# Scan decays from running sums spread through DRAM, the skip term folded into the weight matrix

### Which function is being tuned?

```python
proj = x @ W_in.T                                  # z, xBC, dt_raw
xc = silu(conv4(xBC));  x_ssm, B_ssm, C_ssm = split(xc)       # 4 heads of 128, state 64
dt = softplus(dt_raw + dt_bias)
A = -exp(A_log)
xd = x_ssm * dt[..., None]
A_cs = cumsum(dt * A)                              # in a chunk
Lmat = exp(segsum(dt * A))                         # exp(A_cs[q] - A_cs[k]), q >= k
Y_diag = einsum('bcqgn,bckgn,bghcqk,bckghp->bcqghp', C, B, Lmat, xd)
states = einsum('bckgn,bghck,bckghp->bcghnp', B, exp(A_cs[-1] - A_cs), xd)
prev = scan(carry * exp(A_cs[-1]) + states)
Y_off = einsum('bcqgn,bcghnp,bghcq->bcqghp', C, prev, exp(A_cs))
y = Y_diag + Y_off + x_ssm * D[:, None]
y = y * rsqrt(mean(y * y) + EPS)
x = x + (y * silu(z)) @ W_out.T
x = x + experts(layernorm(x))                      # grouped top-6 of 64, and a shared expert
```

### What does the change do?

The running sums of `dt * A` are made for all four tiles of a sequence by one product (`cs`), transposed by another (`cst`), stored in DRAM and loaded back so that every partition holds them (`csb`). ScalarE makes the decays from them: the difference as a Relu with the sum as its bias, the exponential, and a scaling by `dt` head by head; x is copied without a scale. The diagonal matrix of D is added to the weight matrix `Wt` on GpSimd, in place of a product on TensorE. C is multiplied by its decays on GpSimd, already transposed, in place of a scaling on VectorE, a transpose and a copy. The bank of `bSEG` becomes a third bank of `bR`. The diff, cut to its core:

```diff
@@ -46,9 +46,11 @@
 SLOTS = [("ssq", "C"), ("sel", "D"), ("out0", "C"), ("out1", "C"), ("m8", "A"), ("dt", "A"),
-         ("m4", "A"), ("router", "C"), ("m5", "A"), ("m6", "A"), ("gate", "C"), ("up", "C"), ("m7", "A"),
-         ("m0", "A"), ("m1", "A"), ("down0", "C"), ("down1", "C"), ("m2", "A"), ("m3", "A")]
-BANK = {name: n % 2 for n, (name, _) in enumerate(SLOTS)}
+         ("m4", "A"), ("router", "C"), ("m5", "A"), ("cs", "A"), ("m6", "A"), ("cst", "A"),
+         ("gate", "C"), ("up", "C"), ("m7", "A"), ("m0", "A"), ("m1", "A"), ("down0", "C"),
+         ("down1", "C"), ("m2", "A"), ("m3", "A")]
+RBANKS = 3
-        dth = sb("dth", [P, 2, TILES * H])
-        dA = sb("dA", [P, 2, TILES * H])
-        datri = sb("datri", [P, 2, H, P])
+        dA = sb("dA", [P, TILES * H])
+        csc = sb("csc", [P, 2, TILES * H])
+        crow = zrow[0:TILES * H, 0:P]
+        csb = sb("csb", [P, TILES, H, P])
...
-        sm = sb("sm", [P, 2, P + 6])
...
+                    sp.wait_ge(cst_ready, at(s - 2, 3, 2))
                 sp.dma_start(ct0[:, par], xc[N:2 * N, par, 4, :]).then_inc(ct_moved, 16)
+                sp.wait_ge(crow_ready, at(s, 1))
+                sp.dma_start(cs_rows[par], crow).then_inc(crow_stored, 16)
+                sp.wait_ge(crow_stored, 16 * (s + 1))
+                for j in range(TILES):
+                    if not isinstance(s, int) or s > 0:
+                        sp.wait_ge(gap_ready, at(s - 1, TILES, j))
+                    src = cs_rows[par, j * H:(j + 1) * H, :].rearrange("(o h) q -> o h q", o=1)
+                    sp.dma_start(csb[:, j], src.to_broadcast([P, H, P])).then_inc(csb_loaded[j], 16)
             def load_residual(s):
...
             def front(s, par, j):
-                b = j % 2
...
-                pe.wait_ge(datri_ready, at(s, TILES, j))
-                mm(bSEG[:], strict[:], datri[:, b].rearrange("p h q -> p (h q)"),
-                   start=True, stop=True).then_inc(seg_ready, 1)
                 mm(bSM[:, 0:P], xc[0:N, par, 4, tile], ct0[:, par, tile], start=True, stop=True)
-                tr(bSM[:, P:2 * P], xc[:, par, 4, tile], ident[:])
-                dcol = dA[:, par, j * H:(j + 1) * H]
-                last = mm(bSM[:, 2 * P:2 * P + H], tri[:], dcol, start=True, stop=True)
-                for hl in range(2):
-                    last = mm(bSM[hl * N:(hl + 1) * N, 2 * P + H:2 * P + H + 2], ones[:, 0:N],
-                              dcol.rearrange("p (a b) -> p a b", b=2)[:, :, hl], start=True, stop=True)
-                last.then_inc(small_ready, 1)
+                tr(bSM[:, P:2 * P], xc[:, par, 4, tile], ident[:]).then_inc(small_ready, 1)
...
             def back(s, par, j):
...
                 pe.wait_ge(w_ready, at(s, TILES, j))
                 if j > 0:
-                    pe.wait_ge(cst_copied, at(s, TILES - 1, j - 1))
+                    pe.wait_ge(s_ready, at(s, 3, j - 1))
+                    pe.wait_ge(cst_ready, at(s, 3, j - 1))
                 for h in range(H):
                     a, hl = divmod(h, 2)
-                    mm(bY[:, h * P:(h + 1) * P], dskip_diag[:, h], xc[:, par, h, tile], start=True, stop=False)
-                    last = mm(bY[:, h * P:(h + 1) * P], xd[:, b, h], Wt[:, b, h], start=False, stop=(j == 0))
+                    last = mm(bY[:, h * P:(h + 1) * P], xd[:, b, h], Wt[:, b, h], start=True, stop=(j == 0))
                     if j > 0:
                         last = mm(bY[:, h * P:(h + 1) * P], S[:, b, a], csT[:, b, h], start=False, stop=True)
...
                         pe.wait_ge(skip_made, 1)
-                if name == "dt":
+                if name == "cs":
+                    pe.wait_ge(dt_ready, at(s, 1))
+                    last = mm(dst[:, 0:TILES * H], tri[:], dA[:], start=True, stop=True)
+                elif name == "cst":
+                    pe.wait_ge(csc_ready, at(s, 1))
...
-                fill("m8", "dt")
-                if hasB:
-                    turn_c(it, 1)
-                fill("m4", "LN2a")
+                fill("m8", "dt", "m4", "LN2a")
...
-                fill("router", "m5")
-                if hasB:
-                    turn_c(it, 2)
-                fill("m6")
+                fill("router", "m5", "cs", "m6", "cst")
...
+            def copy_sums(s, spar):
+                act.wait_ge(projA_ready, at(s, len(A_SLOTS), A_SLOTS.index("cs")))
+                fn(csc[:, spar], bR[BANK["cs"]][:, 0:TILES * H], ACT.Copy).then_inc(csc_ready, 1)
+            def copy_row(s):
+                act.wait_ge(projA_ready, at(s, len(A_SLOTS), A_SLOTS.index("cst")))
...
+                fn(crow, bR[BANK["cst"]][0:TILES * H, 0:P], ACT.Copy).then_inc(crow_ready, 1)
+            def decay(s, par, j):
+                act.wait_ge(csb_loaded[j], 16 * (s + 1))
+                act.wait_ge(csc_ready, at(s, 1))
...
+                    for hl in range(2):
+                        r = slice(hl * N, (hl + 1) * N)
+                        last = fn(ecp[r, b], csb[r, j].rearrange("p (a h) q -> p a h q", h=2)[:, :, hl], ACT.Exp)
+                    last.then_inc(ecp_ready, 1)
+                for h in range(H):
+                    last = fn(Ex[:, b, h], csb[:, j, h], ACT.Relu, bias=csc[:, par, j * H + h:j * H + h + 1], scale=-1.0)
+                last.then_inc(gap_ready, 1)
+                act.wait_ge(gap_ready, at(s, TILES, j))
+                flat = Ex[:, b].rearrange("p h q -> p (h q)")
+                fn(flat, flat, ACT.Exp, scale=-1.0).then_inc(exp_ready, 1)
+                act.wait_ge(exp_ready, at(s, TILES, j))
+                for h in range(H):
+                    last = fn(Ex[:, b, h], Ex[:, b, h], ACT.Copy, scale=dts[:, par, j * H + h:j * H + h + 1])
+                last.then_inc(ex_ready, 1)
+            def copy_x(s, j):
...
-                for h in range(H):
-                    last = fn(xd[:, j % 2, h], bXT[:, h * HD:(h + 1) * HD], ACT.Copy,
-                              scale=dth[:, par, j * H + h:j * H + h + 1])
-                last.then_inc(xd_ready, 1)
+                fn(xd[:, j % 2].rearrange("p h q -> p (h q)"), bXT[:], ACT.Copy).then_inc(xd_ready, 1)
...
             def iteration(it, par, hasA, hasB, hasC, before):
                 a, c = it + 1, it - 1
                 if hasB:
-                    scale_x(it, par, 0)
-                    seg_exp(it, 0)
+                    copy_x(it, 0)
                 if hasA:
                     ln1_out(a, 1 - par)
                 if isinstance(it, int) and it == -1:
                     act.wait_ge(w_loaded, 16 * 12)
                     fn(abc[:], abc[:], ACT.Exp).then_inc(abc_exp, 1)
+                if hasB:
+                    decay(it, par, 1)
                 if hasA:
                     copy_in(a, 0)
                     copy_in(a, 1)
...
                     square(it, 0)
-                    scale_x(it, par, 1)
-                    seg_exp(it, 1)
+                    copy_x(it, 1)
                 if hasA:
                     tap(a, 0)
                     dt_exp(a)
                 if hasB:
-                    copy_c(it, 1)
+                    decay(it, par, 2)
                 if hasA:
...
                     tap(a, 1)
...
                 if hasA:
                     tap(a, 2)
-                if hasB:
-                    copy_c(it, 2)
+                    copy_sums(a, 1 - par)
+                if hasB:
+                    decay(it, par, 3)
                 if hasA:
                     tap(a, 3)
+                    copy_row(a)
                     conv_tanh(a, 2)
...
                     z_tanh(a, 1)
                     z_tanh(a, 2)
                     z_tanh(a, 3)
+                    decay(a, 1 - par, 0)
...
-                   ALU.mult).then_inc(w_ready, 1)
+                   ALU.mult).then_inc(w_step, 1)
+                pool.wait_ge(w_step, at(s, TILES, j))
+                tt(Wt[:, b], Wt[:, b], dskip_diag[:], ALU.add).then_inc(w_ready, 1)
+            def decayed_c(s, par, j):
+                b = j % 2
...
+                pool.wait_ge(w_ready, at(s, TILES, j - 1))
+                for hl in range(2):
+                    r = slice(hl * N, (hl + 1) * N)
+                    c = ct0[:, par, tile] if hl == 0 else xc[N:P, par, 4, tile]
+                    last = tt(csT[r, b].rearrange("p (a h) q -> p a h q", h=2)[:, :, hl], ecp[r, b],
+                              c.rearrange("p (o q) -> p o q", o=1).to_broadcast([N, 2, P]), ALU.mult)
+                    if hl == 0:
+                        last.then_inc(cst_half, 1)
+                        pool.wait_ge(cst_half, at(s, 3, j - 1))
+                last.then_inc(cst_ready, 1)
...
                 if hasB:
                     weigh(it, 0)
+                    decayed_c(it, par, 1)
                     sum_squares(it, par, 0)
                 if hasC:
                     root(it - 1, nwc, vec, ln2_var, ln2_root)
                 if hasB:
-                    decay_in(it, par, 2)
                     weigh(it, 1)
```

(109 more changed lines are left out.)

78 lines of the change are left out of this document (20 added, 58 removed).

### Where does the old version spend its time?

One profiled execution on the slowest core, in us unless ns is written; L12 is line 12 of the kernel. 1 busy time (PEld: TensorE's weight loads), 2 busy tenths in 40 slices (PEclk: granted clock), 3 DMA queues, 4 the chain that ended last, 5 costly groups with the idle time before them and its releaser, 6 DMA issues.

```text
span 807.0 us, 12056 instructions
## 1 busy us (share of the span) xinstructions
PE 656.0 (81%) x3221; PEld 432.3 (54%) x3221; DVE 531.0 (66%) x1641; ACT 290.9 (36%) x706; POOL 283.0 (35%) x307
## 2 busy tenths in 40 slices
PE   3658898899989899988989999978551888787893
PEld 2236475556647556645755765756431545454551
DVE  2546568976888896897888688866876433343330
ACT  3344443444444444553444444232010322222220
POOL 3233333423242323332324243231101445554442
PEclk9789898999999899998989999978875866667555
DMA  8001001011102102102010200200202566677642
GB/s 289 6 2 58 1 1 32 2 40 47 34 1 86 32 0 85 32 0 85 0 33 0 85 6 0 85 1 1 85 0 79 153 158 168 143 176 175 162 108 27
DMA packets 38505, 50.06 MB, mean 62 GB/s; under 512 B 4192, under 2 KB 33600, under 8 KB 38336
## 3 DMA queue, kind: packets, MB, share of 16 engines
q1 hardware_dynamic: 32320, 40.17, 16.3%
q0 software_dynamic: 6144, 9.44, 6.7%
HBM read 34.63 MB, written 13.93 MB: 60 GB/s over the span
## 4 chain that ended last, share of the span: by engine, by line
DVE 33%; PE 27%; DMA 18%; issue 14%; ACT 4%; POOL 1%; DVEq 1%; POOLq 1%; ACTq 0%; SPq 0%
DMA out_y<-g,sidxi 18%; PE bR L566 9%; DVE acc L1221 6%; PE bR L581 4%; PE bY L522 2%; DVE acc L1224 2%; PE bY L523 2%; DVE first L1429 2%; DVE sc L1322 2%; PE bSEG L476 1%; DVE dtv L1200 1%; DVE keys L1432 1%; DVE kfirst L1449 1%; PE bY L525 1%; DVE xr L1170 1%
## 5 line engine op out<-in xcount | busy, mean ns | idle before, releaser
L566 PE MATMUL bR<-xnT,win 128*128 128x512 f32 x288 | 155.6, 678 | 29.2 <-DVE acc L1224 27.5
L566 PEld LDWEIGHTS bR<-xnT,win 128*128 128x128 f32 x288 | 57.1, 213 | 90.1 <-issue 50.3
L1051 POOL TENSOR_TENSOR xc<-cth,acc 128x512 f32<-128x512 f32 x40 | 51.0, 1275 | 144.1 <-ACT cth L802 143.4
L1221 DVE SCALAR_TENSOR_TENSOR acc<-bR,cw,acc 128x511 f32<-128x511 f32 x80 | 59.8, 747 | 23.3 <-ACT acc L795 20.3
L1130 POOL DMA_INDIRECT out_y<-g,sidxi x32 | 50.9, 1591 | 67.5 <-DMA out_y<-g,sidxi 50.1
L1058 POOL TENSOR_TENSOR sq<-sq 128x256 f32<-128x256 f32 x32 | 23.3, 728 | 125.2 <-ACT sq L869 125.2
L581 PE MATMUL bR<-wout,g 128*128 128x256 f32 x256 | 63.0, 409 | 2.6 <-DVE ms L1289 2.6
L581 PEld LDWEIGHTS bR<-wout,g 128*128 128x128 f32 x256 | 52.2, 207 | 11.6 <-DVE ms L1289 3.4
L522 PE MATMUL bY<-xc,dskip_diag 128*128 128x128 f32 x256 | 54.3, 295 | 0.9 <-ACT csT L845 0.9
L735 PE MATMUL bY<-wdr,sz 96*128 96x256 f32 x128 | 54.4, 567 | 0.5 <-ACT sz L968 0.5
L523 PE MATMUL bY<-Wt,xd 128*128 128x128 f32 x256 | 51.3, 283 | 0.0
(11 more groups left out here) (193 smaller groups left out, 1412.8 us busy)
## 6 DMA issues: line engine op xcount, KB each, us to landing
wgu<-in_w_gate SPq DMA_DIRECT2D x32, 192.0 KB, 2.6
wgu<-in_w_up SPq DMA_DIRECT2D x32, 192.0 KB, 2.9
wdr<-in_w_down SPq DMA_DIRECT2D x32, 192.0 KB, 4.1
rows<-xr SPq DMA_DIRECT2D x8, 640.0 KB, 3.3
xin<-in_x SPq DMA_DIRECT2D x8, 512.0 KB, 3.7
xres<-in_x SPq DMA_DIRECT2D x8, 512.0 KB, 5.9
out_y<-yo SPq DMA_DIRECT2D x8, 512.0 KB, 4.8
win<-in_w_in SPq DMA_DIRECT2D x1, 1156.0 KB, 5.8
```

The lines of the kernel that those rows point to most:

```text
L566: last = mm(dst[:], win[:, k, m * P:(m + 1) * P], xnT[:, k, :], start=(k == 0), stop=(k == KD - 1))
L1051: tt(xc[:, par, c], cth[:, n % 2], acc[:, n % 2], ALU.mult).then_inc(xc_ready, 1)
L1221: stt(a[:, k:L], src[:, 0:L - k], cw[:, c, 3 - k:4 - k], a[:, k:L], ALU.mult, ALU.add).then_inc(conv_step, 1)
```

### How long did it take before?

| | |
|---|---|
| time, median of 3 runs | 802.21 us |
| times of the runs | 801.87 to 806.15 us |
| span of the profiled execution (its own time is not given apart) | 807.0 us |
| busy: TensorE, its weight loads | 656.0 us (81%), 432.3 us (54%) |
| busy: VectorE | 531.0 us (66%) |
| busy: ScalarE, GpSimd | 290.9 us (36%), 283.0 us (35%) |
| moved by DMA | 50.06 MB |

### Faster or slower?

New time over old: 0.966, so faster.

The changed kernel takes 782.97 us (median of 4 runs, 772.57 to 790.89) against 802.23 us before: the ratio is 0.966, 95% interval 0.957 to 0.975. The ratio leaves out the two runs of the changed kernel that lie over 1.5% above its fastest (784.83 and 790.89). So it is faster by 3.4%, some 27 us, where 7.0% (746 us, a ratio of 0.930) were forecast: half of it, and the time lies above the range. The traced execution of the changed kernel took 772.57 us, so the spans of the two traces lie further apart (36.6 us) than the ratio says.

A forecast was written before the change was run, and what follows sets the result against it. Once TensorE dropped to about 46 us a sequence, VectorE's 52 us with links and waits was to set a pace of 60 instead of 67; eight times that, about 56 us off 802, gave 746 us, range 720 to 775.

The forecast's parts named there:

- TensorE then needs about 46 us a sequence and no longer sets the pace: Pipelined part: TensorE, first at 56.0 of 60 us busy, falls to about 46 us a sequence, below VectorE.
- VectorE's 52 us of work: Pipelined part: VectorE keeps 52 of 53 us a sequence; its links and waits should make that about 60.
- 12 us a sequence from the products: On TensorE: diagonal products (39.6 us), masked products (24.6) and transposes of C (8.0) go, 72.2 us or 12 a sequence.
- The third bank's own price: TensorE's projections: a third bank should end most of the 16.0 us of waiting for the convolution.
- The way to the other side: Decays' block on ScalarE, some 4 us, delays taps and copies: 3 us a sequence net, about 826 us; slower 0.10.
- ScalarE's added work: ScalarE gets 32 decay activations a sequence, loses 16: about 5 to 7 us on 31, staying below VectorE.
- VectorE's saving: VectorE loses three scalings of C a sequence at 0.46 us, each in a chain through ScalarE.
- The trip through DRAM: It starts early in the iteration before its use and should stay hidden; no time was added for it.

### Why was the prediction right in direction and wrong in size?

**The main cause of the outcome: the change puts new waits into TensorE's list, and they eat about half of the forecast gain.** A sequence keeps TensorE busy for 53.9 us instead of 61.2, but idle for 10.3 instead of 5.5, so the pitch, the time from one sequence to the next, fell by 2.5 us. With two of the new waits moved out of the way the kernel took 762.1 us, a ratio of 0.948 (0.942 to 0.954) to the kernel before, where the change as it stands has 0.966 (0.957 to 0.975) and 0.930 was forecast. That is half of the missing share, some 14 of 29 us.

**The step that failed: "TensorE then needs about 46 us a sequence and no longer sets the pace", and VectorE's 52 us of work make about 60.** The sum took busy times as the bound, gave the waits a fixed share, and put the waits that the change itself makes at nothing. VectorE has even less work than forecast, 48 us a sequence (269.2 of 360 us busy, times the pitch of 64.2). Yet the pitch fell by 2.5 us a sequence, not by 7, and no engine is full. The 46 us were also too low by their own rows: 4 to 5 us of waiting were taken off TensorE's 62 us of busy time, which held no waiting. Without that the sum gives about 50; 53.9 were measured. The five lists run in order, and each time that one list reaches an entry whose input is not there, all behind it is late. Two of the waits that the change makes stand one behind the other:

- On ScalarE the third tile's decays, 4.1 us in one piece, stand ahead of the tanh, a tap and the copy of stage C's transposed input. TensorE waited 22.4 us for that copy in 400.
- On TensorE the transpose of the running sums sits in the bank of a convolution that VectorE reads late, ahead of the third tile's output: 14.9 us of waiting in the same 400.

Taking the first away alone (the block moved ahead of the exponential for `dt`, where ScalarE idles) gave 790.1 us, ratio 0.982: the second wait, with the one at the sums themselves, grew from 14.9 to 47.8 us. Taking the second away alone (the transpose moved behind the fourth tile's front) gave 770.0 us, ratio 0.961, not clear of 0.966. Taking both gave the 762.1 us. The pitch with both moves is 61.2 us, close to the 60 forecast. Where the other half went was not tested. The traces show one more wait of the same form: the second tile's decays on ScalarE, again some 4 us, stand ahead of the copy of stage A's transposed input, and TensorE waits 11.0 us in 400 for it with the change and 11.0 with both moves, where it waited 0.0 before.

**What the gain hangs on: three banks for the longer ring of slots, as far as tested, and not the product of D.** With all of the change kept but the projections in two banks, the kernel took 815.4 us, 1.9% slower than before. With the product of D put back on TensorE, and the addition on GpSimd out, it took 779.1 us, ratio 0.973, the same within the spread, though 42.8 us in 400 of TensorE's time came back. The forecast took 12 us a sequence from the products, 4 to 5 from the waits for the bank and for the scaled C. The masked product and the transposes of C were not put back alone.

**The third bank's own price: not shown to be off.** It was said to end most of the 16.0 us of waiting in 400 us, under 3 us a sequence, and that wait did go: it is 0.0 in the trace of after. The far larger difference against two banks (5%) is not that price: with two banks TensorE waited 45.4 us in 400 there, and 32.5 of them because the new slot of the sums puts two neighbouring projections into one bank. What the third bank would give without that was not measured. The Trainium skill (Trainium Kernel Development and Optimization, "Best Practices") says that "consistent bubbles can mean SBUF/PSUM ran out"; the 45.4, 15.0 and 0.0 us of waiting for the convolution with two banks, before and with three agree.

**The way to the other side, ScalarE's block of some 4 us ahead of taps and copies, was a real one.** The block is in the trace (4.1 us) and did hold up TensorE. It ate gain instead of making the kernel slower, and taking it out of the way alone did not show it.

**ScalarE's added work: somewhat under.** Forecast were 5 to 7 us a sequence on 31; by the busy shares 8.3 were added, from 29.9 to 38.2 us (161.2 of 360 at a pitch of 66.7, 214.3 of 360 at 64.2). It is far from full; what the runs show to matter is the work's place in the list.

**VectorE's saving: mis-sized.** The scaling of C was priced at 0.46 us, from a piece of the chain of waits. Such a piece is only the part of an operation that lies on the chain: the whole operation took 1.35 us on average before (24 of them, 32.5 us). The error made the forecast too cautious on VectorE, and did not cause the miss.

**The trip through DRAM stayed hidden.** The broadcast loads land a median 3.9 us after issue. In the iteration shown, TensorE made the transpose at 271.45 us, and ScalarE first used that sequence's loaded sums at 291.55.

Left open: why moving ScalarE's block alone (0.982), or keeping TensorE busy in the wait behind it (0.986), came out slower than the change as it stands (0.966) rather than level with it. VectorE's same 1576 instructions took 494.1 us with the block moved and 484.5 with TensorE kept busy, against 478.1; but they took 495.5 with both moves, the fastest kernel, so this alone does not settle it.

### What carries over to other kernels?

When every engine runs its own list in order, price a change by the entries that stand behind each new one, not by busy time: ask what a new slot waits for and what waits behind it. A wait that is removed without gain may only have uncovered the next one; look at where the idle time went before dropping the theory, and remove both together. A new slot in a ring of PSUM banks costs a turn even if its product is tiny, so place it behind work that is already ready, and look which two old slots it pushes into one bank.

### What did the runs show of the hardware?

A wait of TensorE was followed by slow products: behind one of 3.75 us, in a stretch in which it was busy 5.8 of 10 us, the next 10.3 us were granted 0.50 of the clock, and the router's product took 3.52 us, against 1.90 us at full clock with the block moved. Still, raising the mean clock from 0.91 to 0.94 by products that nobody reads, put into the wait, gained nothing (789.7 us): the next wait, for the convolution, grew from 14.9 to 40.3 us in 400.

VectorE's operations took several times longer in one run than in another at the same shape. A 128x32 comparison took 977 ns on average before and 181 after, and a 128x64 maximum 226 ns after and 936 with ScalarE's block moved. The Trainium skill (SBUF — State Buffer, "Who interferes with whom") says that VectorE and GpSimd share one pair of ports under an exclusive lock, and that a VectorE instruction with two SBUF inputs contends with a GpSimd instruction that reads SBUF. That would fit: in the slow case shown by the trace of the moved block a GpSimd product of 128x512 ran at the same time (272.75 to 274.07 us, the maximum from 272.98 to 274.15). No run here isolates it.
